# One tile after the other in the normalisation, loads of qtg and of the weight segments on GpSimd's queue, and a deferred output store

### What is the reference?

```python
x  = X[8, 2048, 2048]
xn = layernorm(x)                                  # no gain or bias
# s: recurrent layer on xn
Xn = layernorm(xn) * gamma + beta
Q, K, V = split(Xn @ W_in + b_in)                  # W_in 2048 x 6144
K, V = rotary(K), rotary(V)                        # on the first 1024 columns
A  = 0.5 * sum_tokens(K/|K| * V/|V|) + 0.5         # one row of 2048
s  = (A * Q) @ W_out + b_out + xn
# g: gated layer on xn, int32 weights, W = (wq - 128) * scale
g  = silu((silu(xn @ Wg.T) * (xn @ Wu.T)) @ Wd.T)  # hidden width 5632
out = x + s * g
```

### What was edited?

In step A the two pieces become one function: a tile's transposes and evacuations follow its own statistics, and no other tile is issued between them. The variance is no longer copied by ScalarE. All sixteen xn2T evacuations of a group of four tiles go to ScalarE, where they alternated with VectorE. In f2c the loads of qtg (both halves) and of the bf16 down weights (h = 1) move from SyncE's to GpSimd's queue. The output store of a tile is issued in the next tile's turn, ahead of its x_ij load, and the last one after the blocks.

```diff
-    def p1_stageA(h, il):
+    def p1_stepA_tile(h, il):
...
-        def r1f(e, par=par, gi=gi, lnc=lnc, vcol=vcol):
-            sg(e, e.activation(vcol, mvst[par][:, 1:2], AF.Copy))
+        def r1f(e, par=par, gi=gi, lnc=lnc):
             sg(e, e.activation(lnc, mvst[par][:, 1:2], AF.Ln, bias=epsP))
...
-            vg(e, e.tensor_tensor(t2, vcol, rstdA[:, gi:gi + 1], ALU.mult))
+            vg(e, e.tensor_tensor(t2, mvst[par][:, 1:2],
+                                  rstdA[:, gi:gi + 1], ALU.mult))
...
-        return (par, xn_evt, xr2_evt)
-
-    def p1_stageB(h, il, par, xn_evt, xr2_evt):
...
-                if kt % 2 == 0:
-                    evac("scalar", ps, fxs, semS, waits=gw)
-                else:
-                    evac("vector", ps, fxv, semV, waits=gw)
+                evac("scalar", ps, fxs, semS, waits=gw)
...
     for h in range(2):
-        stq = []
         for il in range(8):
-            if il % 4 == 0:
-                while stq:
-                    pil, (ppar, pxn, pxr) = stq.pop(0)
-                    p1_stageB(h, pil, ppar, pxn, pxr)
-            ra = p1_stageA(h, il)
-            stq.append((il, ra))
-            if len(stq) > 1:
-                pil, (ppar, pxn, pxr) = stq.pop(0)
-                p1_stageB(h, pil, ppar, pxn, pxr)
-        while stq:
-            pil, (ppar, pxn, pxr) = stq.pop(0)
-            p1_stageB(h, pil, ppar, pxn, pxr)
+            p1_stepA_tile(h, il)
...
-                    ld = dma("sync", wdB[:, base:base + 11, :],
+                    ld = dma("gpsimd", wdB[:, base:base + 11, :],
                              wds4[j, :, base:base + 11, :],
                              wdl2S[s], waits=w0)
...
-                    qt_evt = dma("sync", qtg[:, part * 4:(part + 1) * 4, :],
+                    qt_evt = dma("gpsimd", qtg[:, part * 4:(part + 1) * 4, :],
...
+                    if pend_out[0] is not None:
+                        pgi, pj, psl, pevt, pbank = pend_out[0]
+                        pend_out[0] = None
+                        odone = dma("sync",
+                                    out[pgi * 128:(pgi + 1) * 128,
+                                        pj * 512:(pj + 1) * 512],
+                                    ostg[psl], outS[psl], waits=[pevt])
+                        bank_free[pbank] = odone
                     x_evt = dma("sync", x_ij[sl],
...
-                    odone = dma("sync",
-                                out[gi * 128:(gi + 1) * 128,
-                                    j * 512:(j + 1) * 512],
-                                ostg[sl], outS[sl], waits=[vv2])
-                    bank_free[id(psY)] = odone
+                    pend_out[0] = (gi, j, sl, vv2, id(psY))
```

More of the change, by code:

```diff
@@ L333, in build_program @@
     kv2_guard = [None]
-    def p1_stageA(h, il):
+    def p1_stepA_tile(h, il):
         gi = h * 8 + il
         par = gi % 2
+        sl = il % 2
         quad = il % 4
@@ L341, in p1_stageA @@
         t2 = tmpA[:, tb + 1:tb + 2]
-        vcol = tmpA[:, tb + 2:tb + 3]
         alias_g = [kv2_guard[0]] if (h == 1 and il < 2) else []
@@ L385, in p1_stageA, with fn2 @@
         sc1 = oneng("scalar", r1f, sem=semS, waits=[agg_done, eps_evt])
-        def fn2(e, par=par, gi=gi, t2=t2, vcol=vcol):
+        def fn2(e, par=par, gi=gi, t2=t2):
             vg(e, e.tensor_tensor(bias2A[:, gi:gi + 1], mnegA[:, gi:gi + 1],
                                   rstdA[:, gi:gi + 1], ALU.mult))
-            vg(e, e.tensor_tensor(t2, vcol, rstdA[:, gi:gi + 1], ALU.mult))
+            vg(e, e.tensor_tensor(t2, mvst[par][:, 1:2],
+                                  rstdA[:, gi:gi + 1], ALU.mult))
             return e.tensor_tensor(t2, t2, rstdA[:, gi:gi + 1], ALU.mult)
@@ L411, in p1_stageA @@
         xr2b_evt[quad] = xr2_evt
-        return (par, xn_evt, xr2_evt)
-    def p1_stageB(h, il, par, xn_evt, xr2_evt):
-        gi = h * 8 + il
-        sl = il % 2
-        quad = il % 4
         last_tp = None
@@ L759, in build_program @@
     xij_free = [None, None]
+    pend_out = [None]
     gs_free = [None]
```

### Where does the old version spend its time?

How to read it: one execution, slowest core, us unless ns; L and a number is a source line. 1 busy time by engine, 2 the same in 40 slices (tenths; PEclk the granted TensorE clock), 3 DMA queues, 4 the chain that set the end, 5 groups by cost and what they waited for, 6 DMA issues and landing times.

```text
span 4134.8 us, 37784 instructions; the slowest of 8 cores (4055.4 to 4134.8 us)
## 1 busy us (share of the span) xinstructions
PE 3048.4 (74%) x13120; PEld 1334.6 (32%) x13120; DVE 1136.5 (27%) x2007; ACT 434.9 (11%) x786; POOL 118.2 (3%) x181
## 2 busy tenths in 40 slices
PE   2776794956857888878856484846999998667668
PEld 1332232422323333333322231322444443223223
DVE  4305636026522222222212132222222221222222
ACT  2211123201110000000000000000000000000000
POOL 1100001000000000000000000000000000000000
PEclk8788995989988888888877787978999999889889
DMA  4483203563224544445463717363222222342441
GB/s 104 100 141 70 57 21 99 104 115 62 49 67 108 110 110 104 102 103 109 112 134 95 173 52 168 74 150 105 72 82 72 82 72 83 108 122 65 129 122 54
DMA packets 171769, 399.02 MB, mean 97 GB/s; under 512 B 35777, under 2 KB 101441, under 8 KB 159809
## 3 DMA queue, kind: packets, MB, share of 16 engines
q0 software_dynamic: 23184, 136.36, 20.6%
q1 hardware_dynamic: 148402, 260.25, 18.7%
HBM read 430.14 MB, written 102.77 MB: 129 GB/s over the span
## 4 chain that ended last, share of the span: by engine, by line
PE 60%; DVE 15%; DMA 13%; SPq 6%; issue 4%; ACT 2%; DVEq 1%; ACTq 0%; POOL 0%; POOLq 0%
PE psX L270 59%; SPq L222 6%; DMA wdB<-wd 4%; DMA qtg<-qts 3%; DVE qtg L816 2%; DMA ropsB<-rops 2%; DMA qts<-qtstg 2%; DVE bnst L363 1%; DVE upstg L742 1%; DVE hT L746 1%; DVE wuB L715 1%; DVE wgB L712 1%; DMA xnT<-xnts 1%; PE psT L290 1%; DVE tmpA L390 1%
## 5 line engine op out<-in xcount | busy, mean ns | idle before, releaser
L270 PE MATMUL psX<-xnT,wgB 128*128 128x512 bf16 x2816 | 739.4, 423 | 215.7 <-DVE wuB L715 191.2
L270 PE MATMUL psX<-wdB,hT 128*128 128x512 bf16 x2816 | 653.1, 393 | 214.5 <-DVE wdB L780 120.4
L270 PE MATMUL psX<-xnT,wuB 128*128 128x512 bf16 x2816 | 636.5, 379 | 0.0
L270 PEld LDWEIGHTS psX<-xnT,wgB 128*128 128x128 bf16 x2816 | 296.9, 107 | 636.8 <-issue 373.3
L270 PEld LDWEIGHTS psX<-wdB,hT 128*128 128x128 bf16 x2816 | 281.3, 100 | 575.9 <-issue 265.6
L270 PE MATMUL psX<-woB,qtg 128*128 128x512 bf16 x1024 | 265.3, 418 | 265.2 <-DVE qtg L816 265.2
L742 DVE TENSOR_SCALAR upstg<-psX,suP 128x512 f32<-128x512 f32 x176 | 132.2, 751 | 1160.6 <-PE psX L270 1160.6
L270 PEld LDWEIGHTS psX<-xnT,wuB 128*128 128x128 bf16 x2816 | 275.4, 98 | 332.4
L270 PE MATMUL psX<-kvbK,xn2T 128*128 128x512 bf16 x1024 | 261.5, 414 | 161.3 <-DVE krst L548 120.4
L738 ACT ACTIVATE sigstg<-psX,sgP 128x512 f32<-128x512 f32 x176 | 121.0, 687 | 1427.4 <-PE psX L270 1427.4
L270 PE MATMUL psX<-kvbV,xn2T 128*128 128x512 bf16 x1024 | 231.4, 379 | 28.0 <-DVE vrst L579 28.0
(11 more groups left out here) (73 smaller groups left out, 1232.1 us busy)
## 6 DMA issues: line engine op xcount, KB each, us to landing
qtg<-qts SPq DMA_DIRECT2D x64, 512.0 KB, 8.2
wgB<-wg POOLq DMA_DIRECT2D x44, 512.0 KB, 6.4
wuB<-wu POOLq DMA_DIRECT2D x44, 512.0 KB, 10.4
wgs<-wgB SPq DMA_DIRECT2D x44, 512.0 KB, 8.3
wus<-wuB SPq DMA_DIRECT2D x44, 512.0 KB, 9.3
wdB<-wd POOLq DMA_DIRECT2D x16, 1408.0 KB, 26.9
wds<-wdB SPq DMA_DIRECT2D x16, 1408.0 KB, 28.6
wgB<-wgs SPq DMA_DIRECT2D x44, 512.0 KB, 3.6
```

Source lines behind the costliest of these rows:

```text
L270: ins = e.matmul(o if o is not None else ps, l, r, start=(start and i == 0), stop=(stop and i == n - 1))
```

### What were the times without the change?

| what | value |
|---|---|
| time, median of 2 runs | 4258.25 us (4107.74 to 4408.76) |
| the profiled execution's own time | 4136.31 us |
| its span, slowest core | 4134.8 us |
| spans of the 8 cores | 4055.4 to 4134.8 us |
| granted TensorE clock, mean of a core | 0.862 to 0.873 |
| PE busy | 3048.4 us (74%) |
| DVE busy | 1136.5 us (27%) |
| ACT busy | 434.9 us (11%) |
| POOL busy | 118.2 us (3%) |
| chain of waits, by engine | PE 60%, DVE 15%, DMA 13%, SyncE's queue 6% |

### What was expected?

It took hand-overs as the bound, TensorE waiting for reloaded weights, qtg and its scaling. Removing 94 us and adding 34 us gave net 60 us off 4107 to 4136 us: 4055 us predicted, range 3970 to 4150 us.

### What happened to the run time?

New time over old: 0.9954, so close to no change.

The changed kernel takes 4109.96 us (median of 43 runs) against 4131.65 us before (42 runs). The ratio is 0.9954, 95% interval 0.9939 to 0.9970: faster by 0.46%, about 19 us, and within 2%. Forecast were 4055 us, a gain of 60 us or about 1.5%. In some executions of these kernels the cores of one die or of both have a lower granted clock (0.81 instead of 0.87 in one that took 4323.74 us); the medians hold such executions, the ratios leave them out.

A forecast was written before the change was run, and what follows sets the result against it.

The forecast's parts named there:

- First half, block changes, 48 us forecast: Down projection, first half: qtg's load no longer stands behind the four weight-segment stores, 12 us at each of four blocks, 48 us.
- The row of 20.19 us: First half's new column blocks: a wait through SyncE's queue, read as standing behind the stores of four weight segments, 20.19 us.
- the way to a time that isn't faster: qtg behind wo's load, saturated DMA engines giving nothing back, normalisation stalling 5 us a tile on x: 4170 us.
- Second half, block changes, 30 us forecast: Down projection, second half: segments load once their last matmul ends, about 10 us earlier at three blocks, 30 us.
- The 16.68 us: Second half, each block change: a queue wait behind segment loads that start only after the last output store, 16.68 us.
- Changes of token group in the middle of a block, 16 us forecast: Mid-block, qtg's load skips waiting for the combination and its store, 2.9 us less a dearer issue, eight times, about 16 us.
- The deferred store changes nothing else: Deferred output store: no other effect, since on SyncE's queue it keeps its place between the same two x loads.
- Step A, 34 us forecast: Normalisation: tile order almost free, all-ScalarE evacuations and x loads queued behind spills about 30 us; 34 us added in all.
- The order of the tiles: Normalisation without the overlap of two tiles: 11.6 us a tile against 11.3, so almost no cost per tile.
- The evacuations: Normalisation's xn2T evacuations, all on ScalarE: estimated 16 us for 12 us, four times.
- the forecast's 30 us: Normalisation: the all-ScalarE xn2T evacuation plus x loads now queued behind the spills add about 30 us.
- f2c's 94 us: Down projection: total time removed, from 48 us, 30 us and about 16 us at block and mid-block changes.

### Why was the prediction wrong?

The direction was right and the size was not: 60 us were forecast and 19 came. The main cause of the measured gain is that in the down projection (f2c) the last output store of a token group, which waits for the combination on VectorE, no longer stands ahead of the next loads on SyncE's in-order queue. It is shown twice: with the store deferred alone the kernel took 0.9857 of the time before, and with the loads moved to GpSimd's queue alone 0.9898. TensorE's gap at a block change of the second half went from 43.3 us to 33.0 and 33.9. The gain of the whole change is half as large because the new step A, the normalisation with one tile after the other, gives 21 us back: with the old step A put back the ratio is 0.9902 instead of 0.9954.

Step by step:

- **First half, block changes, 48 us forecast: the step that failed.** It said that qtg, no longer behind the stores of the weight segments, would come 12 us earlier at each of four blocks. At the three changes of block the median gap fell by 3.2 us, from 72.4 to 69.2, and ahead of the first block it rose from 82.4 to 84.6 us: about 7 us in all, less than the changes of one kernel differ (61.1 to 79.3 us). The row of 20.19 us that the forecast took for time behind the stores is the queue issuing qtg's own loads while the DMA engines are full; without it qtg's loads were issued at once, on GpSimd's queue, and VectorE waited 31.54 us for them instead of 31.34. The forecast named the reason as the way to a time that isn't faster: qtg now stands behind the wo load, and the DMA engines are busy from end to end in both kernels. In both, wo and the stores still land ahead of qtg. With qtg issued ahead of wo in the changed kernel (ratio 0.9865 instead of 0.9954) it landed 10 us earlier, but the wait then ended with wo at about the old time, and each block lost 6.6 us, about the 7.3 us in which qtg is scaled. So in this stretch a load's place decided only what comes after its landing, and the bytes decided the end. The Trainium skill, page "DMA: Bandwidth & Descriptors", section "Issuing engines are not separate DMA queues", says that DMAs started by the scalar, sync or gpsimd engine run on the same 16 DMA engines and interleave. By that, a new queue brings no bandwidth; the trace agrees, with the engines 80% busy or more in nearly every slice of such a gap before and after.
- **Second half, block changes, 30 us forecast: right.** Three gaps fell by 9.8 us each, 29 us. The reason was right and not the only one: the forecast named the start of the segments after the last store and credited the queue move. Moving the segments alone made the gap 33.7 us (ratio 0.9952), but deferring the store alone, with no queue moved, made it 33.0. The 16.68 us that the forecast called a queue wait behind the segment loads are, as in the first half, the issuing of qtg's own loads.
- **Changes of token group in the middle of a block, 16 us forecast: the direction right, the size too large.** The eight gaps fell by 1.0 us in the first half and 1.6 in the second, together 10 us. The dearer issue was under-sized: with the store deferred and the load still on SyncE's queue they fell by 3.3 us, from 20.6 to 17.3.
- **"The deferred store changes nothing else": right only beside the queue moves.** There no effect is seen (0.9902 with it, 0.9898 without, both with the old step A). The sentence looked at the store's place between two x loads and missed its place between two token groups, where it passes behind the segment and qtg loads. Alone it is the best single part of the change, 0.9857.
- **Step A, 34 us forecast: the sign right, the size too large by 13 us, and the terms wrong both ways.** It measured 9.7 and 8.5 us in the two stretches, 21 us by the timed runs. The order of the tiles was to cost almost nothing, 11.6 us a tile against 11.3. It cost the most: from the first GpSimd pass to the last in a half it takes 93.3 us where it took 83.7. The forecast read one kind of tile, 11.29 us before and 11.95 now, and missed that the second tile of each four had followed in 7.2 us, where it now takes 11.8. The evacuations, 16 us against 12 for sixteen of them and four times, were over-sized: 13.9 us against 11.1, and alternating them again gave back 2.4 and 0.6 us in the two stretches and nothing beyond the intervals in the time (0.9944). The rest of the forecast's 30 us was a stall on x loads, and it didn't come: behind the first x load none ends a wait in the chain of any core. That the sum comes near 21 us is luck, as two terms missed in opposite ways.

The errors don't cancel over the whole: of f2c's 94 us about 48 came (14 and 34 in the two halves), with about 21 us against it. That would be 27 us; 19 were timed, and the traces' slowest cores differ by 30.

### What carries over to other kernels?

A queue starts its DMAs in program order, so look at the last store of each loop body: if it waits for an engine's result, every load behind it for the next body waits too. Try to put the store behind those loads, which cost nothing here, before moving the loads to a dearer queue. A step that alternates (here four tiles with an overlap at three of them) is read over its whole period and not from one tile. Where the DMA engines are full up to the landing, as in the gaps above, count bytes and not places, and order the loads so that the one with work behind it (here qtg and its 7 us of scaling) lands ahead of the one that TensorE uses as it is.

### What did the runs show of the hardware?

A load on GpSimd's queue was slower to start and to land than on SyncE's. At a group change the last of the four qtg parts, alone on the DMA engines, landed 11.2 us after the last matmul on the old qtg with GpSimd's queue and 9.4 us after it with SyncE's (medians of all group changes, changed kernel and deferred store alone). The first issue began 0.72 us after that matmul against 0.24, the issues followed each other every 0.74 us against 0.54, and the first part landed 3.96 us after its issue began against 3.60. The Trainium skill, page "DMA: Bandwidth & Descriptors", section "Specifications", puts the first byte at about 1 us on the gpsimd path and 0.6 us on the sync path. The trace agrees, with 0.36 us between the two for the first part.

Issuing a load can hold SyncE's queue for long when the DMA engines are full: at the first half's block changes of the kernel before, the issue of the third qtg part took 19.6 us (15.1 to 21.1), where at a group change an issue takes about 0.5. On GpSimd's queue the same issue took 0.76 us and the load waited after it instead; qtg landed at about the same time either way (64.6 and 61.4 us).

A tiny operation of VectorE took over ten times as long beside GpSimd's pass over xn_t. The timeline of the kernel before:

```profile
650.83 0.16 DVE L388 TENSOR_TENSOR bias2A<-mnegA,rstdA 128x1 f32<-128x1 f32 x1 [0.94 <-ACT rstdA L384]
650.95 2.05 POOL L400 TENSOR_SCALAR xn_t<-x_t,mnegA,rstdA 128x2048 f32<-128x2048 f32 x1 [8.98 <-ACT rstdA L384]
651.10 1.91 DVE L390 TENSOR_TENSOR tmpA<-tmpA,rstdA 128x1 f32<-128x1 f32 x1
653.11 0.16 DVE L391 TENSOR_TENSOR tmpA<-tmpA,rstdA 128x1 f32<-128x1 f32 x1
```

The multiply of one element per partition took 0.16 us ahead of the pass and behind it. Beside it, it took 1.91 us and ended at 653.01, just behind the pass at 653.00. The Trainium skill, page "SBUF — State Buffer", section "SBUF: two separate sides", says that VectorE and GpSimd share a port pair as an exclusive lock, which a VectorE operation with two SBUF inputs can meet. The trace agrees, in both kernels (1.67 us beside the pass in the changed one).
